# Where one batch's middle chain stands in the static order of a two-batch hybrid attention kernel

### What does this kernel compute?

```python
x = x + attn_a(layernorm(x), W, b)                  # causal softmax attention, 16 heads of 8
x = x + ffn(layernorm(x), weight_q, weight_scale, bias)
x = x + attn_b(layernorm(x), norm_w, w_q, w_k, w_v, w_out, scorer_w, scorer_b)
x = x + ffn(layernorm(x), weight_q, weight_scale, bias)

# ffn: scale = max|x| / 127 of each row; round(x / scale) @ weight_q.T; * scale * weight_scale + bias
# attn_b:
h = x * rsqrt(mean(x * x) + 1e-6) * norm_w
q, k, v = h @ w_q, h @ w_k, h @ w_v                 # 16 heads of 64
ll = causal scores inside windows of 128 tokens
_, idx = top_k(h @ scorer_w + scorer_b, 32)         # of all 1024 tokens of the sequence
lg = scores against k[idx], masked where idx > own position
attn = softmax(concat(ll, lg))
out = x + (attn over the window's v and v[idx]) @ w_out
```

### Which lines change?

A constant `CHAIN` of 69 modelled microseconds is put between the last causal step and the local steps. Batch 0's chain takes its modelled times from the end of step 7 instead of from the end of step 3, so that on every engine all of its items stand behind those of steps 4 to 7. The first local step's projections are placed inside the chain, from its offset 45 on. Batch 1's chain and all local items move by `CHAIN` and keep their order among themselves. The chain's and projections' PSUM banks are given out by the general rule: the projections of step 0 now use banks 4 and 5 in turn, not banks 0 to 3. No instruction is added or taken away.

```diff
 END_A = start_a(STEPS_A) + 8.0
 PROLOGUE_B = 12.0
-START_B = END_A + PROLOGUE_B
+CHAIN = 69.0
+START_B = END_A + CHAIN + PROLOGUE_B
...
 def f_time(b, offset):
 
     if b == 1:
-        return END_A + 3.0 + 1.5 * offset
-    if offset >= TOP:
-        return start_a(STEPS_A - 1) + 1.0 + offset - TOP
-    return gather_time(GROUPS - 1) + 3.5 + 1.6 * offset
+        return END_A + CHAIN + 3.0 + 1.5 * offset
+    return gather_time(STEPS_A - 1) + 3.5 + min(offset, 68.0)
...
 def first_projections(lag):
 
-    items = [(start_a(STEPS_A - 1) + 6.0 + 1.6 * n + lag, "b", name, 0) for n, name in enumerate(PROJECTIONS)]
-    return items + [(END_A + 5.0 + 1.0 * n + lag, "b", name, 1) for n, name in enumerate(PROJECTIONS)]
+    items = [(f_time(0, 45.0) + 1.6 * n + lag, "b", name, 0) for n, name in enumerate(PROJECTIONS)]
+    return items + [(END_A + CHAIN + 5.0 + 1.0 * n + lag, "b", name, 1) for n, name in enumerate(PROJECTIONS)]
...
 for _what, _name, _at in PE_ORDER:
     if _what == "f" and _at == 0:
         place((_what, _name, _at), 6)
-    elif _what == "b" and _name in PROJECTIONS and _at == 0:
-        place((_what, _name, _at), PROJECTIONS.index(_name) % 4)
     elif _what in "fg" or (_what == "b" and _name[0] in "pqkv"):
```

### Where does the old version spend its time?

The page is one execution under the profiler, slowest core; times in us unless marked ns, Lnnn a source line. Parts: engine busy times, 40 slices in busy tenths (PEclk is TensorE's granted clock), DMA queues, the critical chain, the costliest instruction groups (busy, mean ns, idle before and its releaser), DMA issues. The chain is left out here.

```text
span 723.6 us, 13303 instructions
## 1 busy us (share of the span) xinstructions
PE 616.3 (85%) x4876; PEld 376.4 (52%) x4876; DVE 423.0 (58%) x1195; ACT 395.5 (55%) x854; POOL 260.0 (36%) x512
## 2 busy tenths in 40 slices
PE   7579899999998797897986759898999899998971
PEld 3345334444442342434434647666777677776751
DVE  5544767777778476376207447479455565555533
ACT  3323256766665365365544437666376667766750
POOL 1013106133152736703125635922134453244223
PEclk9678789999999799597879889999999999999996
DMA  2354002133321030000000000000000000000000
GB/s 80 60 83 63 1 1 44 26 111 94 48 45 22 20 49 3 1 0 2 1 1 0 1 1 1 1 2 1 1 2 1 16 1 17 2 1 16 2 1 14
DMA packets 13527, 15.21 MB, mean 21 GB/s; under 512 B 2543, under 2 KB 8435, under 8 KB 13463
## 3 DMA queue, kind: packets, MB, share of 16 engines
q1 hardware_dynamic: 13095, 13.78, 9.8%
q10 hardware_dynamic: 368, 0.59, 0.5%
HBM read 3.61 MB, written 1.05 MB: 6 GB/s over the span
## 5 line engine op out<-in xcount | busy, mean ns | idle before, releaser
L1144 ACT ACTIVATE probs<-PS 128x512 f32<-128x512 f32 (+1 forms) x304 | 161.3, 577 | 128.5 <-PE PS L1343 125.2
L835 DVE TENSOR_REDUCE neg<-PS 128x1 f32<-128x640 f32 (+7 forms) x176 | 173.3, 1025 | 75.9 <-PE PS L1323 75.5
L1343 PE MATMUL PS<-qst,kst 75*128 75x512 bf16 (+3 forms) x384 | 107.6, 351 | 10.6 <-ACT probs L1144 8.6
L1320 PE MATMUL PS<-kst,qst 72*128 72x512 bf16 (+3 forms) x384 | 107.1, 357 | 10.7 <-DMA kst<-parts 5.8
L648 POOL TENSOR_SCALAR_AFFINE_SELECT probs<-probs 128x128 f32<-128x128 f32 (+2 forms) x176 | 60.0, 348 | 147.1 <-ACT probs L1144 144.0
L1213 ACT ACTIVATE pr<-pr,nmin 128x160 f32<-128x160 f32 x256 | 89.6, 417 | 39.7 <-DVE nmin L987 39.7
L987 DVE CUSTOM_DVE_ANT_0 pr<-PS,masks 128x160 f32<-128x160 f32 x256 | 66.0, 318 | 42.8 <-PE PS L1498 42.5
L1364 PE MATMUL PS<-probs,va 128*16 128x512 f32 (+3 forms) x768 | 79.0, 533 | 5.8 <-POOL probs L648 5.8
L1320 PEld LDWEIGHTS PS<-kst,qst 72*128 72x128 bf16 x384 | 36.1, 105 | 58.5 <-issue 22.0
L999 DVE TENSOR_REDUCE sums<-pr 128x6 f32<-128x960 f32 (+1 forms) x48 | 49.8, 1037 | 27.6 <-ACT pr L1213 27.4
L1343 PEld LDWEIGHTS PS<-qst,kst 75*128 75x128 bf16 x384 | 34.0, 105 | 59.5 <-ACT probs L1144 35.3
(11 more groups left out here) (175 smaller groups left out, 870.2 us busy)
## 6 DMA issues: line engine op xcount, KB each, us to landing
qst<-parts SPq DMA_DIRECT2D x72, 64.0 KB
kst<-parts SPq DMA_DIRECT2D x63, 64.0 KB
xs<-in_L_attn_a_x_dram SPq DMA_DIRECT2D x2, 512.0 KB, 4.4
out_dram<-xs SPq DMA_DIRECT2D x4, 256.0 KB, 2.2
kst<-parts ACTq DMA_DIRECT2D x9, 64.0 KB
qst<-nT SPq DMA_DIRECT2D x32, 6.0 KB
wk<-in_L_attn_b_w_k_dram SPq DMA_DIRECT2D x1, 512.0 KB, 3.7
wv<-in_L_attn_b_w_v_dram SPq DMA_DIRECT2D x1, 512.0 KB, 4.5
```

Source lines behind the costliest of these rows:

```text
L835: dve.tensor_reduce(neg[:, q % 2, h0:h0 + nh, t], src, X, ALU.max, negate=True).then_inc(max_drained, 1)
L1144: act.activation(probs[:, at % PROB_SLOTS, 0:nh * wide], PS[:, SCORE_BANK[q, u], 0:nh * wide], ACT.Exp).then_inc(exped, 1)
L1320: mm = pe.matmul(PS[:, bank, at:at + ws], qst[i][0:ROWS, h, P * t:P * (t + 1)], kst[i][0:ROWS, h, s0:s0 + ws], start=True, stop=not last_p ...
L1343: mm = pe.matmul(PS[:, bank, n * wide:(n + 1) * wide], kst[i][0:MROWS, h0 + n, P * j:P * (j + 1)], qst[i][0:MROWS, h0 + n, lo_:lo_ + wide] ...
```

### How long did it take before?

| | before |
|---|---|
| median of 3 runs | 725.32 us (723.59 to 725.79) |
| the profiled execution | 725.36 us, span 723.6 us |
| TensorE matmul busy | 616.3 us (85%) |
| VectorE busy | 423.0 us (58%) |
| ScalarE busy | 395.5 us (55%) |
| GpSimd busy | 260.0 us (36%) |

### What did the forecast say?

TensorE was taken to bound the causal part up to step 3, with batch 0's chain between later steps. 725.3 - 56.6 + 69 - 1.4 + 1 = 737 us, rounded down to 736 us, range 724 to 747 us.

### Did it help?

Run time went up by 4.7%.

The changed kernel takes 757.83 us (median of 4, 752.42 to 762.5) against 724.46 us before (median of 4, 720.09 to 725.79). The ratio is 1.0469 with a 95% interval of 1.0385 to 1.0553: slower by about 33 us. The forecast was 736 us.

A forecast was written before the change was run, and what follows sets the result against it.

The forecast's parts named there:

- Direction and outline of the mechanism: Whole kernel: steps 4 to 7 gain 56.6 us, the chain's whole latency comes back; slower, chance 0.85.
- Three steps of 30 us and a last one of 23 us: Causal steps 4 to 7 without the chain: 113 us instead of 169.6, a gain of 56.6 us.
- That is 69 us: Batch 0's chain alone after step 7: GpSimd's items 18.8 us, top-k and loads 13.7, slower clip, rest 32.
- the rest: In the lone chain: statistics and roots, linear layer, residual additions, picked keys and values, handovers, estimated at 32 us.
- The clip of the values to be quantised: In the lone chain: slows towards 4.9 us where GpSimd adds the bias beside it.
- About 1 us for a lower clock after the chain: Local steps: the only addition there, about 1 us, as their order stays the same.
- 1.4 us, the old handover: Between step 7 and the local steps: the former handover, 1.4 us, is taken off the time.
- The sum: Whole kernel: 725.3 - 56.6 + 69 - 1.4 + 1 = 737 us, rounded down to 736 us.
- The way to the other side, a chain of 55 us and 720 us in all: Lone chain nearer 55 us through more overlap, step 7 only 21 us, kernel 720 us; faster had chance 0.10.
- The rival: the clock: Chain and local steps: lower clock causes the loss; added matmuls would save 25 us or more; no chance given.

### Why was the prediction wrong in size and right in direction?

**Main cause.** The change took batch 0's middle chain out from between causal steps 4 to 7 and let it run alone. Steps 4 to 7 then took 130.4 us instead of 169.6, a gain of 39.2 us. From the end of step 7 to the first local softmax it took 78.1 us instead of 2.7, a loss of 75.5 us. The local part kept its 338 us. The difference of 36.3 us, less 3.0 us by which the start of this execution was shorter and 0.3 us in the local part, is the measured 33.0 us. The chain is a line of short items that wait for each other across four engines. Between the causal steps about half of its length is hidden behind work that keeps TensorE busy; alone all of it shows.

**The chain has no slack on its longest path.** With the lone chain's three normalisations (z, hn and xnb) moved from GpSimd (6.2 us each) to VectorE (2.1 us each), the stretch fell from 78.1 to 69.9 us: the full 8 us of the two on its longest path. The local part took 338.5 us, as before. This rests on the profiled execution; the kernel's time, 752.84 us beside 718.69 us of the kernel before on that chip, scattered too much to show 8 us. With the part ahead of the top-k put back between the steps, the kernel took 743.03 us against 757.83 us, and the trace tells the halves apart. The first half costs 31.5 us between the steps against 46.2 alone, the second 7.7 against 29.2. More than half of the loss, 21.5 us, comes from the second half, where the top-k of one partition, on a VectorE that has few maxima left, and the projections had been nearly free.

The Trainium skill, "Perfetto Trace Analysis", section "Optimization Strategy", says that where a kernel's most contended engine changes over time, interleaving those regimes may help. The traces agree: the interleaved chain costs 39.2 us and the separate one 75.5 us.

**Steps of the prediction:**

- *Direction and outline of the mechanism* (the steps gain, the whole latency of the chain comes back, the local part is as before): right. The sizes of both large terms failed.
- *"Three steps of 30 us and a last one of 23 us", 113 us*: this step failed, and it was the largest net miss, 17 us. The steps took 32.6, 32.6, 31.4 and 33.8 us. I took 30.0 us from steps 1 to 3, where scores rotate over three PSUM banks; from step 4 on the code gives them two, since the third was kept for the chain, and the change leaves that as it is. With three banks in all steps and nothing else changed, the steps took 30.0, 30.0, 28.3 and 25.8 us, 114.1 in all, and the kernel 744.06 us: 13.8 us less by the medians, 16 in the steps. The waits of TensorE's weight loads for ScalarE to free a bank in these steps fell from 35.6 to 15.4 us. That the sum then lies so near to the forecast is in part luck, as the last two steps missed 30 and 23 us in opposite directions. The line that assigns the banks was there to read; no row of a step before step 4 could show it. The Trainium skill, "Perfetto Trace Analysis", section "Optimization Strategy", says that the same gap repeating on an engine that should be saturated can mean that PSUM is too small for the next tile; the two waits agree.
- *"That is 69 us" for the chain*: 78.1 us, a net miss of 9 us that hides larger ones. z, hn, xnb and the top-k lasted as forecast (6.2 us each, and 14.2 us). The step that failed is the estimate of 32 us for "the rest": on the path it measured 50.8 us. That is 8.3 us ahead of z, 15.9 us from the clip to hn, 9.6 us from hn to the top-k, and 17.0 us from the last top-k operation to the first local softmax, over the picked tokens' products, copies and first scores at a granted clock of 0.50. Two items were counted too high and offset 10 us of it. xnb's 6.2 us were hidden behind the transpositions and score products. The clip of the values to be quantised took 0.69 us and not 4.9, which had been read from batch 1's clip between the local steps; batch 0's own clip took 0.68 us in the kernel before.
- *"About 1 us for a lower clock after the chain"*: nothing was seen; the local part took 338.0 us against 338.3. The clock fell in the chain itself, for which the sum had no term.
- *"1.4 us, the old handover"*: no row showed it. From the end of step 7 to the first local softmax the kernel before took 2.7 us. The start of the local steps, given as 396 us, is 395 us by the prediction's own terms (326 + 69).
- *The sum*: the steps add 17.4 us and the chain 9.1 us to the forecast's 737.3; the handover and the clock take off 1.3 us each, and the start, shorter in this execution, 3.0. That gives 758.2 us, against 758.29 us of the profiled execution.
- *The way to the other side, a chain of 55 us and 720 us in all*: did not come about. Even with TensorE kept busy it took 75.3 us.

**The rival: the clock.** TensorE's granted clock fell to 0.50 in the chain, and one could blame it. With added matmuls in TensorE's idle stretches it was granted 0.91 to 0.97 until about 13 us before the chain's end; the chain became 2.8 us shorter and the kernel took 755.61 us. In the last stretch the clock was 0.50 there too, with TensorE busy for 10 us; I estimate that this hides at most another 5 us. So the clock is a small part of the 75.5 us: 2.8 us shown, and up to 5 more not tested.

**What between-step placement costs.** In the kernel before, moving the same three normalisations from GpSimd to VectorE shortened steps 4 and 5 from 90.7 to 77.6 us and the kernel by 1.5% (interval 0.9 to 2.2%). In the kernel before, TensorE's weight loads had waited 9.0 us in these steps for causal masks that GpSimd made, once for 4.8 us right behind its hn; after the move these waits were 2.2 us. The granted clock rose from 0.82 to about 0.94, and its share of the 13 us was not told apart from that of the waits. So a good part of what the old order lost came from one engine's long items ahead of short ones, and not from the interleaving as such. The rest stays: without any chain the two steps took 65.2 us.

The two score banks belong to this account, as the third was kept free for the chain. With three banks and the chain alone the kernel still took 744.06 us, 2.9% more than the kernel before.

The Trainium skill, "GPSIMD Engine Reference", section "Engine selection", gives elementwise work to VectorE, with GpSimd about twice slower for two-input operations and nearly at line rate for one input. The normalisations have one tensor input, and here eight of them took 6.2 us on GpSimd and 2.14 us on VectorE, 2.9 times; the measurement decides.

**What stays open.** The cost of the second half's projections apart from its top-k was not separated. How much of the gain of the move to VectorE is clock, and what a full clock would do in the chain's last stretch, is open. Why the stretch up to step 3 varies between 208.7 and 213.1 us, step 7 with two banks between 31.3 and 33.8, and the local part between 334.5 and 338.5, was not looked into.

### What carries over to other kernels?

Before a latency-bound chain is taken out of a busy phase, add up two numbers from the trace: what the phase loses by hosting it (here 39 us), and how long the chain's longest path is alone, counted engine by engine with every handover (here 78 us). When a step length is read from one stretch and used for another, check that buffers and banks rotate alike in both; here two score banks instead of three cost 14 to 16 us in four steps. Take an item's length from the same batch and stretch, too: the clip of another batch was seven times as long. If hosting seems dear, look first for a long item of one engine ahead of short ones that others wait for, and move that item.

### What was not expected of the hardware?

In the run with added matmuls, TensorE's clock fell back near the end of the chain although TensorE was busy there. These windows of that run are the top-k, part of the products of the picked tokens, and the first local scores:

```profile
383.30:397.50 14.20, 11.26 (x56) 5.60 (x54) 13.82 (x18) 2.86 (x5) 0.00 (x0) 1.00 0.01 1
...
403.00:407.00 4.00, 4.00 (x19) 3.57 (x18) 0.00 (x0) 0.30 (x1) 0.00 (x0) 0.50 0.00 0
...
411.00:413.00 2.00, 2.00 (x26) 1.67 (x25) 1.25 (x6) 0.00 (x0) 0.00 (x0) 1.00 0.00 0
```

In the first TensorE is busy for 11.3 of 14.2 us, idle for the last 3 of them, and is granted 1.00, that is 2.4 GHz. In the second it is shown busy for all 4.00 us and is granted 0.50, the level of 1.2 GHz, and so it is from 399 to 409 us; in the third, busy as fully, it is granted 1.00 again. I had expected the upper level wherever TensorE is shown as fully busy. The same 16 products took 3.62 us here and in the changed kernel, and in the kernel before, where TensorE was granted 1.00 for them, about half:

```profile
359.83 1.87 PE L1430 MATMUL PS<-onehot,hn 128*128 128x32 f32 x16
```

Why the clock was at the lower level under full busy time is not shown by these runs.
